# Identity matmuls in a spare bank over the stage boundaries of a four-layer conditioned network

**Profile.** How to read it: one execution, slowest core, us unless ns; L and a number is a source line. 1 busy time by engine, 2 the same in 40 slices (tenths; PEclk the granted TensorE clock), 3 DMA queues, 4 the chain that set the end, 5 groups by cost and what they waited for, 6 DMA issues and landing times. The chain is left out here.

```text
span 1380.4 us, 34890 instructions
## 1 busy us (share of the span) xinstructions
PE 1144.5 (83%) x13802; PEld 805.5 (58%) x13802; DVE 784.5 (57%) x1583; ACT 627.7 (45%) x1064; POOL 283.0 (21%) x297
## 2 busy tenths in 40 slices
PE   1589998689478988599786589999999999998498
PEld 1256666456246666456475456666666666666366
DVE  5368887623257777635477645565555555555322
ACT  0344443354345453343275764454555444543153
POOL 5434533011323332001163410000000000000131
PEclk9889999989679999999898799999999999999799
DMA  7344343000345453000100111111111111111101
GB/s 256 83 106 95 91 110 82 3 0 1 70 98 113 93 117 75 2 1 1 61 2 0 47 79 45 32 32 40 34 30 34 42 30 30 33 43 31 31 24 38
DMA packets 38351, 73.70 MB, mean 53 GB/s; under 512 B 8096, under 2 KB 24928, under 8 KB 34656
## 3 DMA queue, kind: packets, MB, share of 16 engines
q1 hardware_dynamic: 38240, 72.13, 21.0%
HBM read 40.59 MB, written 14.73 MB: 40 GB/s over the span
## 5 line engine op out<-in xcount | busy, mean ns | idle before, releaser
L535 DVE TENSOR_REDUCE top<-att_s_ps 128x8 f32<-128x1024 f32 x128 | 156.2, 1220 | 73.0 <-PE att_s_ps L672 73.0
L1679 PE MATMUL att_m_ps<-att_ht,w 128*128 128x256 f32 x512 | 122.4, 393 | 12.8 <-ACT att_ht L1515 12.8
L457 ACT ACTIVATE att_probs<-att_t_ps,all_masked_cols 128x1024 f32<-128x1024 f32 x64 | 71.3, 1113 | 114.5 <-PE att_t_ps L699 114.5
L455 ACT ACTIVATE att_probs<-att_t_ps,all_masked_cols 128x1024 f32<-128x1024 f32 x64 | 71.3, 1114 | 108.5 <-PE att_t_ps L699 108.5
L1679 PEld LDWEIGHTS att_m_ps<-att_ht,w 128*128 128x128 f32 x512 | 90.4, 191 | 37.0 <-ACT att_ht L1515 15.4
L1598 DVE RECIPROCAL att_recip<-att_sum_ps 128x512 f32<-128x512 f32 x32 | 107.3, 3353 | 3.0 <-PE att_sum_ps L1747 1.0
L1538 ACT ACTIVATE att_probs<-att_t_ps 128x512 f32<-128x512 f32 x128 | 71.3, 599 | 82.2 <-PE att_t_ps L1723 82.0
L1522 ACT COPY att_qk<-att_m_ps 128x512 f32<-128x512 f32 x128 | 74.9, 585 | 69.9 <-PE att_m_ps L1679 69.9
L1719 PEld LDWEIGHTS att_t_ps<-att_qk 64*128 64x128 f32 x1024 | 77.8, 187 | 44.9 <-issue 28.3
L1719 PE MATMUL att_t_ps<-att_qk 64*128 64x128 f32 x1024 | 95.3, 304 | 0.4 <-DVE att_top_t L1582 0.4
L1498 POOL TENSOR_TENSOR tokens<-tokens,att_gated_bias 128x256 f32 (+1 forms) x16 | 11.7, 730 | 406.1 <-DVE att_xn L282 406.0
(11 more groups left out here) (235 smaller groups left out, 2278.3 us busy)
## 6 DMA issues: line engine op xcount, KB each, us to landing
att_spread<-att_recip SPq DMA_DIRECT2D x256, 64.0 KB, 2.0
q_scratch<-att_q_parts SPq DMA_DIRECT2D x16, 384.0 KB, 2.6
q_stack<-q_scratch SPq DMA_DIRECT2D x32, 192.0 KB
k_scratch<-att_k_parts SPq DMA_DIRECT2D x16, 384.0 KB, 6.1
k_stack<-k_scratch SPq DMA_DIRECT2D x32, 192.0 KB
q_stack<-q_scratch SPq DMA_DIRECT2D x32, 128.0 KB
k_stack<-k_scratch SPq DMA_DIRECT2D x32, 128.0 KB
gates_l<-gate_scratch SPq DMA_DIRECT2D x1, 4096.0 KB, 11.9
```

Of the source, the lines that this page charges most:

```text
L455: e = nc.scalar.activation(out, scores_in, ACT.Exp, scale=m.all_masked[:, n:n + 1, 1])
L535: nc.vector.tensor_reduce(top[n % 2][:].rearrange("p (r k) -> p r k", r=2)[:, :, QUAD * half:QUAD * (half + 1)], s_ps[:].rearrange("p (r h ...
L1679: last = nc.tensor.matmul(m_ps[i % 2][:, C * k:C * (k + 1)], m.w3[:, at:at + 128], ht[:], start=True, stop=True)
```

**Old kernel.**

| what | value |
|---|---|
| median of 3 runs | 1385.45 us (1384.62 to 1390.35) |
| the profiled execution's own time | 1382.44 us |
| its span in the trace | 1380.4 us |
| granted TensorE clock, mean of the span | 0.949 |
| TensorE matmul busy | 1144.5 us (83%) |
| VectorE busy | 784.5 us (57%) |
| ScalarE busy | 627.7 us (45%) |
| GpSimd busy | 283.0 us (21%) |

**Computes.**

```python
x = L0(x, cond, mask_bf1)   # ada layer norm, q/k/v, rotary, softmax(q k / sqrt(8)) v, wo; then gelu MLP
x = L1(x, cond, mask_ik0)   # rms norm, q/k/v, masked softmax(q k / sqrt(8)) v, proj; then silu(x1) * x2 MLP
x = L2(x, cond)             # softmax over q's features, softmax over k's tokens, k^T v, q ctx; silu(norm) @ out, gated by cond
x = L3(x, cond)             # modulated layer norm, softmax(q k / 8) v with 64-wide heads, gated; then gelu MLP, gated
```

**Change tried.** A new function issues a number of 128x512 float32 matmuls of the identity with the constant rows, and their output is never read. Setup issues 8 of them after its own matmuls, once the constants have been made. Each later stage issues 3 at the start of its TensorE stream and 2 at its end (the last MLP none at its end), into a bank of PSUM that is not in use there. The 8-wide attentions issue 6 (layer 0) or 10 (layer 1) more between the last transpose of the fill and the first scores. No wait of another engine depends on any of them, except that all engines meet at the end of a stage.

```diff
--- before.py
+++ after.py
@@ -79,6 +79,12 @@
     return sb, ps
 
 
+def keep_running(nc, m, bank, times):
+
+    for _ in range(times):
+        nc.tensor.matmul(bank, m.ident[:], m.rows[:, 0:BANK], start=True, stop=True)
+
+
 def apart(engine):
 
     engine.nop(nofuse=True)
@@ -110,6 +116,7 @@
         bn = sb("bn", [128, NB, 6])
         mod_ps = ps("mod_ps")
         gate_ps = ps("gate_ps")
+        idle_ps = ps("idle_ps")
         s = sems(ctx, nc, "setup", "mod_in", "x_in", "mask_in", "w_in", "made", "silu", "mod_mm", "mods",
                  "tables", "gates", "masks", "bn", "stats", "scratch", "spread", "chain")
         block = ctx.enter_context(nc.Block())
@@ -183,6 +190,8 @@
                                  cond[:] if name.startswith("l0") else silu_cond[:], start=True, stop=True)
             nc.tensor.matmul(gate_ps[0:NB, 0:2 * D], silu_cond[:], mod_w[:, GATE_COL:NMODW],
                              start=True, stop=True).then_inc(s.mod_mm, 1)
+            pe.wait_ge(s.made, 15)
+            keep_running(nc, m, idle_ps[:], 8)
 
         @block.vector
         def _(dve):
@@ -730,6 +739,7 @@
                                             start=True, stop=True)
                 last.then_inc(s.out_mm, 1)
 
+            keep_running(nc, m, s_ps[:, 0:BANK], 3)
             for u in range(2):
                 for b in range(G):
                     transposed(G * u + b)
@@ -737,6 +747,7 @@
                     project(u, which)
             for k in range(2 * G, AHEAD):
                 transposed(k)
+            keep_running(nc, m, s_ps[:, 0:BANK], 10 if layer else 6)
             scores(0, 0)
             scores(0, 1)
             turn_tops(0)
@@ -771,6 +782,7 @@
             sums(NB - 1, 0)
             sums(NB - 1, 1)
             project_out(NG - 1)
+            keep_running(nc, m, s_ps[:, 0:BANK], 2)
 
 
 def mlp(nc, m, io, layer):
@@ -972,6 +984,7 @@
                     transposed(g + 2)
                 project_down(g, i, p)
 
+            keep_running(nc, m, out_ps[0][:], 3)
             transposed(0)
             up(0, 0)
             transposed(1)
@@ -982,6 +995,8 @@
                     step(2 * i + p, i, p, True, True)
             step(NG - 2, NG // 2 - 1, 0, True, False)
             step(NG - 1, NG // 2 - 1, 1, False, False)
+            if layer != 3:
+                keep_running(nc, m, x_ps[:], 2)
 
 
 
@@ -1274,6 +1289,7 @@
                                             ctx_sb[g % 2][:, D * b:D * (b + 1)], start=True, stop=True)
                 last.then_inc(s.y_mm, 1)
 
+            keep_running(nc, m, y_ps[:], 3)
             transposed(0)
             project_keys(0)
             project_queries(0)
@@ -1294,6 +1310,7 @@
                 if g + 2 < NG:
                     transposed(g + 2)
             result(NG - 1)
+            keep_running(nc, m, q_ps[:], 2)
 
 
 def gated_output(nc, m, io):
@@ -1406,12 +1423,14 @@
                                             start=True, stop=True)
                 last.then_inc(s.out_mm, 1)
 
+            keep_running(nc, m, out_ps[0][:], 3)
             transposed(0)
             transposed(1)
             for g in range(NG):
                 project(g)
                 if g + 2 < NG:
                     transposed(g + 2)
+            keep_running(nc, m, y_ps[0][:], 2)
 
 
 
@@ -1796,6 +1815,7 @@
                         turn_tops(n + 1, 1 - b)
                     sums(n, b)
 
+            keep_running(nc, m, s_ps[0][:], 3)
             transposed(0)
             project_qk(0, range(NJ))
             scores(0, 0, 0, 0, 0)
@@ -1811,6 +1831,7 @@
             for half in range(2):
                 weighted(NB - 1, 1, 1, half)
             project_out(NG3 - 1)
+            keep_running(nc, m, s_ps[0][:], 2)
```

**Outcome.** About level: a run takes 0.48% less time than it did.

The changed kernel takes 1379.78 us (median of 13 runs, 1377.82 to 1384.8) against 1386.15 us for the kernel before (13 runs, 1383.07 to 1390.35). The ratio is 0.9952, with a 95% interval of 0.9938 to 0.9965: about 6.6 us less (4.9 to 8.6), where about 14 us less, 1372 us, was forecast. Single runs of each of the two kernels are up to 7 us apart, so the two profiled executions (spans 1380.4 and 1379.4 us) happen to show only 1.0 us of it.

The account below looks back on a forecast made before the run. Serial fills through TensorE and ScalarE, slowed at seams by a halved clock, were taken as the limit. Gains of 7.5, about 2, about 2 and 1.5 us per 8-wide layer made about 14 us: 1372 us, 8 in 10 for 1364 to 1381.

Parts of the forecast that it names:

- That the dummies hide: At stage seams, two dummies at a stage's end (1.8 us) and three at a start (2.7 us) are almost off the path.
- dummies at half clock: Losing case: ten dummies take about 15 us, seams' threes overrun the gap; 1393 us, slower by over 0.5% at 0.03.
- The 7.5 us of the MLP seams: At three MLP seams, the held clock saves about 2.3 us on up products and 0.5 us on transposes each; 7.5 us.
- The 1.5 us from each wait for the stacks: At the first scores of each 8-wide layer, dummies filling the stack wait gain 1.5 us, though the clock may fall again.
- The other fills: Layer 1's attention fill gains about 2 us; linear, gated and 64-wide stages gain about 2 us together.

**Why the prediction had the right sign and twice the size.**

The kernel became faster mainly because the clock held at 1.00 over seams (the boundaries between stages) where it had fallen to 0.50, which shortens the serial fills. With the dummies at the three seams into an MLP alone, the kernel took 1382.1 us against 1386.61 us, ratio 0.9973 (0.9959 to 0.9988): about 3.7 of the 6.6 us. At layer 0's MLP, transposes fell from 1.11 to 0.66 us and the first four up products (the MLP's first products) from 6.03 to 3.70 us, and the stage from 77.60 to 75.33 us. That much of the mechanism was right; its size failed in three steps.

**That the dummies hide.** The forecast put two at a stage's end and three at a start almost off the path. At the MLP seams that is what the trace shows: the first transposes come 1.56 us after the norm's scale with and without them at layer 0. It failed at layer 0's attention. TensorE had been idle since 23 us, the three dummies needed 4.72 us instead of 2.81, and the first transposes came 2.94 us after the scale instead of 1.17. The first products behind them were at half pace again (2.08 us for the first), the first q parts, which the stacks are made from, were done 16.3 us after the scale instead of 15.1, and the first scores started after 35.5 us instead of 32.9. The forecast had named dummies at half clock as the way to lose, and counted it as unlikely. The stage took 239.8 to 241.3 us in four traces without dummies at its start (mean 240.5) and 241.5 to 243.6 in four with them (mean 242.5): 2.0 us lost where none was forecast. The late transposes need not cost that: with only setup's dummies removed, the first products ran warm (1.12 us for the first) and the first scores came 33.8 us after the scale, as early as without dummies (one trace; the stage took 241.5 us all the same). With no dummies ahead of layer 0 and all the others kept, the kernel took 1375.67 us, ratio 0.9931 (0.9914 to 0.9948), against 0.9952 (0.9938 to 0.9965) for the whole change; the intervals overlap, so the loss is seen in the traces and not shown in the time. The three at the 64-wide attention's start were slow as well (5.09 us, transposes 3.31 us after the scale instead of 1.05), but that stage, 515.9 to 518.2 us in all traces, shows no loss.

**The 7.5 us of the MLP seams.** This is the term that was mis-sized most. It took layer 0's seam, 2.3 us on the up products and 0.5 on the transposes, for all three (three times 2.8 would be 8.4 us); in the changed kernel the stages gained 2.3, 0.9 and 0.3 us. At layer 0 the up products and transposes saved 2.8 us, and the wait for ScalarE's modulated tokens before the second group gave back 0.5 (2.24 instead of 1.73 us). In the MLPs of layers 1 and 3 the clock fell again 4 us after the norm's scale, as the up products began, though TensorE's longest idle time since the dummies was the 1.66 us wait for ScalarE's modulated tokens; layer 1's first up products took 8.83 us (9.24 before the change), and 7.13 us where the clock held (stage 99.3 instead of 101.0 us). Layer 3's seam also had less to give: its first up products took 5.20 us before the change, not 6.03, and 5.40 us after it. Where the clock did hold for them (3.70 us, in two other kernels) it fell in the next wait, so that the second group took 4.92 and 5.40 instead of 3.70 us. Layer 0's seam kept its clock in all six kernels with dummies there. Layer 1's lost it in three of the five with the same dummies there, at the same distances between the instructions to within 0.01 us; with one more dummy in the wait it kept it, in one trace. Why stays open.

**The 1.5 us from each wait for the stacks.** The first scores wait for DMA, and 6 and 10 dummies filled those waits in layers 0 and 1. The forecast expected the short bursts after the wait to lose the clock again and still counted a gain. The clock was back at 0.50 at 382.3 us in layer 1, 0.2 us before the first scores, and 0.8 us into them in layer 0. A burst at full clock takes 0.40 instead of 0.61 us, out of 1.93 us from one burst to the next, so there was little to win. Without these dummies the kernel took 1377.73 us, ratio 0.9945 (0.9924 to 0.9966), no slower than with them: nothing came of this term that can be measured. A gain of 1 or 2 us is not excluded by that interval.

**The other fills.** The forecast had 2 us in layer 1's attention fill and 2 us in the linear, gated and 64-wide stages. Layer 1's attention averages 230.3 us in three traces without dummies at its start and 229.1 us in five with them, about 1.2 us; the linear and 64-wide stages gain about 0.7 us each in the same way, and the gated output nothing (35.0 to 35.1 us in all). The sizes are near the forecast, but in all three stages the traces with and without dummies overlap (227.3 to 230.5 against 230.0 to 230.5 us in layer 1's attention), so these gains are not shown.

By the traces the sum is 3.5 (the MLPs, from the changed kernel's one trace) less 2.0, plus 1.2 and 1.4 (differences of averages): about 4 us, where the forecast's terms add up to 14.5. The timed gain is 6.6 us, and the rest lies within what one trace of each kernel can differ by.

**A theory of the study that fell.** The clock column shows 1.00 until 51 us in the kernel before and falls to 0.50 at about 27 us with the setup dummies, which looked as if these had cost layer 0 its clock. With them removed the kernel did not become faster (0.9962, 0.9947 to 0.9978), and with them alone it did not become slower (1.0007, 0.9992 to 1.0022). One 128x512 product took 1.92 us at 41.6 us under the shown 1.00 and 1.87 us under the shown 0.50: TensorE was at half pace in both. The Trainium skill (TensorE: Matmul & The Clock Gate, What's actually happening) says that "the default state is throttled, and activity releases the throttle"; these durations agree. In the Trainium skill the same page's section Seeing it yourself warns against fully trusting single recorded clock events; here it was not a recorded change that misled but the 1.00 shown ahead of the first one, beside half-pace matmuls.

**What to carry to other kernels.**

Dummy matmuls that hold TensorE's clock pay where the engine comes warm out of a stage and the next fill follows within microseconds (here 1.5 us between the dummies of the two stages at layer 0's MLP); behind a long idle time (10.55 us at layer 0's attention) they run at half pace themselves, and the first real instruction queues behind them. Before multiplying one seam's gain by the number of seams, follow the clock to the end of each fill: here it fell again with no wait inside the fill longer than 1.7 to 2.2 us, and what a held clock saves in one group can be given back in the next. An edit at one seam can also go along with a fall of the clock at another that it does not touch: layer 1's MLP, with the same dummies at its seam, took 99.3 us in two kernels and 101.0 us in three. Read the pace of matmuls from their durations, and take the clock column only where it has changed at least once.

**What the runs showed of the hardware.**

Until its first recorded change the granted clock is shown as 1.00 while TensorE runs at half pace: in the kernel before, two records of 128x512 take 1.92 us at 41.6 us, and 1.02 us at 44.9 us, with 1.00 shown for both. In layer 1's MLP the clock fell in a stretch in which TensorE was never idle for more than 1.66 us. Where it holds, four float32 128x512 products in a row take 3.70 us, about 0.93 us each. The time of one kernel varied by up to 10.5 us between runs on one chip (1376.18 to 1386.72 us without the setup dummies).
